# Two-layer transformer, 8 cores: second attention's scores in 32-row strips, two heads side by side, and four small moves

### Which function is being tuned?

```python
# x: (16, 512, 128) f32; layer 0, then layer 1
xn = layernorm(x)
x = x + causal_attention(xn, Q, K, V, W) + (silu(xn @ wg.T) * (xn @ wu.T)) @ wd.T     # 16 heads of 64, hidden 384
xn = layernorm(x)
# second attention: 16 heads of 8, no mask; the keys are a table of positions, the same for every head
q, v = heads(xn @ Wq.T), heads(xn @ Wv.T)
q = q * cos + rotate_half(q) * sin
k_pos = cos + rotate_half(ones) * sin                       # (512, 8)
p = softmax(einsum('bhid,jd->bhij', q, k_pos) * 8 ** -0.5)
attn = einsum('bhij,bhjd->bhid', p, v) @ Wo.T + bo
x = x + attn + mixture_of_8_experts(xn)                     # all experts computed, weighted by a top-2 routing
```

### Which lines change?

- In groups 1 to 7 of the second attention, the two matmuls of one `scores` call belong to two heads of a pair and to one key block each way, and every `scores` matmul reads only the 32 rows of its head. Group 0 keeps the order of its blocks and also reads only 32 rows. The exponentials write to where these blocks belong.
- `bo` is added to x in pieces of 128 columns on GpSimd: batch 0 behind heads 24 and 25 of layer 0, batch 1 after the strips of batch 1 are copied. Before, it was one instruction of 1,024 columns after the second norm.
- VectorE: the first norm's steps 0 to 2 go one place later; one step, not two, of the second norm follows each maximum; the reciprocal of a unit's second head comes ahead of `y_low`; the last head's scaling is done by VectorE; the hidden layer's last product comes ahead of `y_low` and of maximum 6.

```diff
@@ vector program, between the attentions
             ffn.vector_multiply(dve, 0, 1)
+            ffn.vector_multiply(dve, 0, 2)
+            at0.y_low(dve, at0.last)
             at1.vector_maxima(dve, range(6, at1.AHEAD))
-            at0.y_low(dve, at0.last)
-            ffn.vector_multiply(dve, 0, 2)
@@ gpsimd program
-                at0.normalise(pool, g)
+                if g < 2 * UNITS - 1:
+                    at0.normalise(pool, g)
@@ gpsimd_behind
+    elif g == 24:
+        w.wait_constants(pool)
+        at1.add_bias(pool, 0, range(0, 2))
+    elif g == 25:
+        at1.add_bias(pool, 0, range(2, NB))
@@ Attention0.vector_units
             self.c.beside.vector(dve, u, 3)
+            self.invert(dve, unit, 1)
+            if unit.number == UNITS - 1:
+                self.normalise(dve, 2 * UNITS - 1)
             if exists(unit - 1):
                 self.y_low(dve, unit - 1)
-            self.invert(dve, unit, 1)
@@ Beside
-    STEPS0 = {(0, 1): (0, 1, 2), (0, 3): (3, 4, 5), (1, 0): (6, 7, 8), (1, 3): (9, 10, 11), (2, 0): (12, 13)}
+    STEPS0 = {(0, 2): (0, 1, 2), (0, 3): (3, 4, 5), (1, 0): (6, 7, 8), (1, 3): (9, 10, 11), (2, 0): (12, 13)}
@@ Attention1
-    DOWN, NORM, NORM_FROM, NORM_AFTER_EACH = (0, 1), (0, 2), 22, 2
+    DOWN, NORM, NORM_FROM, NORM_AFTER_EACH = (0, 1), (0, 2), 22, 1
+    def blocks(self, group, s, half):
+        if group == 0:
+            return [(s, 2 * half + n) for n in range(2)]
+        return [(s // 2 * 2 + n, s % 2 * 2 + half) for n in range(2)]
@@ scores
-        for n in range(2):
-            key = 2 * half + n
-            mm = pe.matmul(self.s_bank[half][:, n * SEQ:(n + 1) * SEQ], self.c.keys[:, s, 1, key * P:(key + 1) * P],
-                           self.qmT[group % 2][:, :], start=True, stop=True)
+        for n, (head, key) in enumerate(self.blocks(group, s, half)):
+            rows = slice(head * STRIP, (head + 1) * STRIP)
+            mm = pe.matmul(self.s_bank[half][:, n * SEQ:(n + 1) * SEQ], self.c.keys[rows, head, 1, key * P:(key + 1) * P],
+                           self.qmT[group % 2][rows, :], start=True, stop=True)
@@ take_pair
-        wait(act, self.scored, 2 * GH * group + GH if pair else 2 * GH * (group - 1))
+        wait(act, self.scored, 2 * GH * (group - 1))
@@ exponentials
-        act.activation(self.probT[group % 2][:, s, 2 * half:2 * half + 2, :].rearrange("p k t -> p (k t)"),
-                       self.s_bank[half], ACT.Exp, scale=ROT_SCALE).then_inc(self.exp_done, 1)
+        (head, key), (last, _) = self.blocks(group, s, half)
+        probT = self.probT[group % 2]
+        out = probT[:, head, key:key + 2, :] if head == last else probT[:, head:last + 1, key, :]
+        act.activation(out, self.s_bank[half].rearrange("p (n t) -> p n t", n=2), ACT.Exp, scale=ROT_SCALE
+                       ).then_inc(self.exp_done, 1)
@@ add
-        dve.wait_ge(self.bias_added, 1)
+        dve.wait_ge(self.bias_added, b + 1)
@@ add_bias, new; Attention1.gpsimd calls it for batch 1 behind copy_strips, in place of the one addition
+    def add_bias(self, pool, b, tiles):
+        c = self.c
+        pool.wait_ge(c.norm1.normed_ready, NB * (b + 1))
+        for t in tiles:
+            x = c.x[:, b * NB + t, :]
+            op = pool.tensor_tensor(x, x, c.bo[:, :], ALU.add)
+        if tiles.stop == NB:
+            op.then_inc(self.bias_added, 1)
```

More of the change, by code:

```diff
@@ L377, in gpsimd_behind @@
         norm1.normalise(pool, 0, range(3, NB))
+    elif g == 24:
[3 more added lines that the diff above has]
+        at1.add_bias(pool, 0, range(2, NB))
     elif g == 26:
-        w.wait_constants(pool)
         pool.wait_ge(at1.cleared, 2)
@@ L763, in __init__ @@
             sem, ("max_done", "lo_done", "sums_inverted", "prob_ready", "y_lo_done", "z_added"))
+        self.last_prob_ready = sem("last_prob_ready")
         self.first_ready, self.first_hi, self.first_lo = map(sem, ("first_ready", "first_hi", "first_lo"))
@@ L842, in turn @@
         bank, keys = self.pT_bank[k], self.TURNS[k]
-        pe.wait_ge(self.prob_ready, g + 1)
+        if g == 2 * UNITS - 1:
+            pe.wait_ge(self.last_prob_ready, 1)
+        else:
+            pe.wait_ge(self.prob_ready, g + 1)
         wait(pe, self.pT_copied, 3 * (g - 1) + k + 1)
@@ L1034, in invert, with normalise @@
         dve.reciprocal(self.inv_total[j][:, :], self.total[j][:, :]).then_inc(self.sums_inverted, 1)
-    def normalise(self, pool, g):
+    def normalise(self, eng, g):
         j = g % 2
-        pool.wait_ge(self.sums_inverted, g + 1)
+        eng.wait_ge(self.sums_inverted, g + 1)
         for i in range(NB):
             prob = self.prob[j][i][:, :]
-            op = pool.tensor_scalar(prob, prob, self.inv_total[j][:, i:i + 1], 1.0, ALU.mult, ALU.mult)
-        op.then_inc(self.prob_ready, 1)
+            op = eng.tensor_scalar(prob, prob, self.inv_total[j][:, i:i + 1], 1.0, ALU.mult, ALU.mult)
+        op.then_inc(self.last_prob_ready if g == 2 * UNITS - 1 else self.prob_ready, 1)
     def y_low(self, dve, unit):
@@ L2010, in gpsimd @@
         c.norm1.normalise(pool, 1)
[L2011 to L2014, removed]
         for b in range(1, BATCH):
@@ L2019, in gpsimd @@
             self.copy_strips(pool, b)
+            self.add_bias(pool, b, range(NB))
             for group in range(b * NG, (b + 1) * NG):
```

### What does the profiler show before the change?

The page is one execution under the profiler, slowest core; times in us unless marked ns, Lnnn a source line. Parts: engine busy times, 40 slices in busy tenths (PEclk is TensorE's granted clock), DMA queues, the critical chain, the costliest instruction groups (busy, mean ns, idle before and its releaser), DMA issues.

```text
span 386.5 us, 8353 instructions; the slowest of 8 cores (383.1 to 386.5 us)
## 1 busy us (share of the span) xinstructions
PE 359.0 (93%) x2872; PEld 204.3 (53%) x2872; DVE 262.9 (68%) x732; ACT 280.6 (73%) x638; POOL 208.2 (54%) x313
## 2 busy tenths in 40 slices
PE   7979999999999999997887799999999899999995
PEld 7546666565676667665453142333334226666663
DVE  4787665576676766662789678878887415666666
ACT  1679999998987998998556466776775766556562
POOL 5588889888996673995731637010000004655551
PEclk9999999999999999999999899999999999999999
DMA  5646555543443433330000000000000000000000
GB/s 134 201 106 148 135 136 138 125 98 105 101 108 92 107 79 70 83 81 3 0 2 0 2 0 2 1 0 2 3 0 2 1 2 0 3 2 28 2 2 27
DMA packets 15257, 20.56 MB, mean 53 GB/s; under 512 B 2800, under 2 KB 9200, under 8 KB 15216
## 3 DMA queue, kind: packets, MB, share of 16 engines
q1 hardware_dynamic: 15072, 19.78, 21.3%
q10 hardware_dynamic: 144, 0.26, 0.2%
HBM read 7.71 MB, written 0.52 MB: 21 GB/s over the span
## 4 chain that ended last, share of the span: by engine, by line
PE 71%; DVE 14%; ACT 11%; issue 3%; POOL 1%; DVEq 0%; ACTq 0%; POOLq 0%
PE psum L1126 12%; PE psum L864 9%; PE psum L852 7%; PE psum L1677 7%; PE psum L1651 6%; PE psum L1137 5%; DVE at_neg_max L1865 5%; PE psum L1664 5%; PE psum L836 5%; PE psum L802 3%; ACT at_probT L954 3%; ACT at_prob L943 3%; PE psum L816 2%; DVE psum L1027 2%; PE psum L168 2%
## 5 line engine op out<-in xcount | busy, mean ns | idle before, releaser
L1865 DVE TENSOR_REDUCE at_neg_max<-psum 128x1 f32<-128x512 f32 x128 | 83.5, 685 | 18.9 <-PE psum L1651 18.6
L1041 POOL TENSOR_SCALAR at_prob<-at_prob,at_inv_total 128x128 f32<-128x128 f32 (+3 forms) x128 | 65.7, 531 | 32.9 <-DVE at_inv_total L1034 32.9
L1816 ACT ACTIVATE at_probT<-psum 128x1024 f32<-128x1024 f32 x64 | 62.6, 1022 | 25.7 <-PE psum L1664 25.5
L1027 DVE CUSTOM_DVE_ANT_0 psum<-psum,causal 128x512 f32<-128x512 f32 (+3 forms) x128 | 59.0, 523 | 31.2 <-PE psum L836 31.2
L943 ACT ACTIVATE at_prob<-psum,at_neg_max 128x512 f32<-128x512 f32 (+3 forms) x128 | 67.0, 550 | 11.2 <-DVE at_neg_max L1027 11.2
L1193 POOL TENSOR_TENSOR hidden_lo<-product,hidden_hi 128x512 f16<-128x512 f32 x33 | 37.6, 1158 | 39.1 <-ACT hidden_hi L1182 38.8
L1651 PE MATMUL psum<-keys,qT 128*128 128x512 f16 x128 | 45.3, 387 | 7.4 <-DVE at_neg_max L1865 6.5
L954 ACT ACTIVATE at_probT<-psum 128x512 f32<-128x512 f32 (+3 forms) x128 | 45.7, 454 | 1.1 <-PE psum L852 0.6
L852 PE MATMUL psum<-ident,at_prob 128*128 128x128 f32 x320 | 41.3, 276 | 2.8 <-POOL at_prob L1041 2.8
L1664 PE MATMUL psum<-at_qmT,keys 128*128 128x512 f16 x128 | 38.4, 385 | 4.4 <-ACT at_qmT L1783 2.8
L836 PE MATMUL psum<-at_key,at_query 128*128 128x128 f16 (+7 forms) x256 | 40.9, 299 | 0.3 <-ACT at_prob L943 0.2
(11 more groups left out here) (244 smaller groups left out, 786.4 us busy)
## 6 DMA issues: line engine op xcount, KB each, us to landing
at_key<-at_halves SPq DMA_DIRECT2D x60, 128.0 KB, 2.4
at_query<-at_halves SPq DMA_DIRECT2D x60, 64.0 KB, 2.0
loaded_moe<-in_moe SPq DMA_DIRECT2D x4, 512.0 KB, 4.4
loaded_moe_down<-in_moe_down SPq DMA_DIRECT2D x2, 512.0 KB, 4.2
keys<-in_keys SPq DMA_DIRECT2D x4, 256.0 KB, 3.2
loaded_qk<-in_qk SPq DMA_DIRECT2D x3, 256.0 KB, 9.5
loaded_v<-in_v SPq DMA_DIRECT2D x1, 512.0 KB, 3.7
loaded_w<-in_w SPq DMA_DIRECT2D x1, 512.0 KB, 9.4
```

The costliest lines, as they stand in the source:

```text
L1027: op = dve.tensor_tensor_reduce(out=self.place[i], in0=self.place[i], in1=mask, scale=-1.0, scalar=-MASKED, op0=ALU.add, op1=ALU.min, accu ...
L1041: op = pool.tensor_scalar(prob, prob, self.inv_total[j][:, i:i + 1], 1.0, ALU.mult, ALU.mult)
L1816: act.activation(self.probT[group % 2][:, s, 2 * half:2 * half + 2, :].rearrange("p k t -> p (k t)"), self.s_bank[half], ACT.Exp, scale=RO ...
L1865: dve.tensor_reduce(self.neg_max[group % 2][:, t, s:s + 1], self.max_bank[n % 2], AX_X, ALU.max, negate=True).then_inc(self.max_done, 1)
```

### How fast was the old version?

| what | value |
|---|---|
| time, median of 3 runs (lowest to highest) | 389.52 us (388.27 to 389.57) |
| profiled execution: time; span of its slowest core | 388.47 us; 386.5 us |
| busy PE, DVE, ACT, POOL | 359.0, 262.9, 280.6, 208.2 us |
| stretch 240 to 250 us: PE, DVE, ACT busy | 9.76, 8.52, 7.35 us |
| stretch 280 to 290 us: PE, DVE, ACT busy | 9.50, 8.70, 7.64 us |
| stretch 200 to 210 us: PE, DVE busy, granted clock | 8.04, 9.33 us, 1.00 |
| stretch 210 to 220 us: PE, DVE busy, granted clock | 7.09, 7.36 us, 0.83 |
| the last head of layer 0: exponentials end; VectorE's subtraction for yT_lo starts; its reciprocal starts; GpSimd's scaling ends | 177.94; 179.00; 179.61; 181.93 us |
| `scores` (L1664), 128 matmuls of 512 columns: busy, mean of one | 38.4 us, 385 ns |

### Did it help?

Change in run time: +0.49%.

| | before | changed |
|---|---|---|
| median of 15 runs each (lowest to highest) | 389.26 us (386.25 to 390.32) | 390.76 us (389.73 to 391.95) |
| ratio, 95% interval | | 1.0049 (1.003 to 1.0068) |
| span of the slowest core in the profiled execution | 386.5 us | 388.7 us |
| span of the quickest core | 383.1 us | 383.1 us |
| busy PE, DVE, ACT, POOL | 359.0, 262.9, 280.6, 208.2 us | 361.1, 264.0, 281.1, 207.1 us |

The kernel became about 0.5% slower; 7 us less had been forecast.

A forecast was written before the change was run, and what follows sets the result against it. TensorE was taken as busiest in the second attention, with VectorE close behind and bounding much of the gain. Score pairs 4.5 + bias addition 1.8 + earlier product 0.5 + scaling 0.3 = about 7 us, giving 382.5 us, range 378.5 to 387 us.

The forecast's parts named there:

- The bound: Second attention: TensorE busiest (9.5 to 9.8 of each 10 us), VectorE close behind; TensorE sheds about 12 us, mostly not reaching the end.
- Score pairs: Second attention, groups 1 to 7: a pair costs about 0.22 us, not 0.43 us; 4 to 5 us over some 28 steps.
- The bias addition: GpSimd's 2.34 us addition made VectorE's tiny cast beside it take 1.99 us; moving it gives back 1.8 us.
- The earlier product: Hidden layer's last product no longer waits behind the subtraction: first scores up to 1 us sooner, perhaps half kept.
- The last head's scaling: Scaling (2.05 us on GpSimd) starts earlier on VectorE but delays the values' projection: 0.3 us net.
- Reciprocals and norm steps: The earlier reciprocals and respaced norm steps stay off the path: near nothing.
- The lower end of the range: Second attention: if steps shrink by the full 0.43 us, 11 us go; the range's lower end was 378.5 us.
- The way to a slower end: Strips run one after another and a gappy TensorE gets less clock over 60 us: about 396 us; slower 0.04.

### Why was the prediction wrong?

The main cause of the measured 390.76 us against 389.26 us: the scores of the first group, which became 32-row matmuls, let TensorE's granted clock fall to 0.50 on three of the eight cores for 10 to 14 us between 207 and 228 us of the span, and on a fourth for about 3 us. That cost the slowest core 4.7 us (its stretches there against those of a core at full clock), and the time is that of the slowest core. With all 128 rows in group 0 alone, and everything else of the change kept, no core fell in the second attention and the kernel took 386.1 to 387.9 us. With strips only from group 2 on it took 386.37 us, 0.8% less than before.

Two steps of the prediction failed. It priced a pair of score matmuls at 0.22 us instead of 0.43 us and counted 4 to 5 us for that; the measured price is 0.32 us with another 0.11 us on the max score beside it, and a core at full clock gained about 0.4 us. And it gave the clock no term in the sum; the clock then cost the slowest core 3 us more than before (4.69 us against about 1.64 us). The first took away the gain, the second made a loss of it.

Point by point:

- **The bound.** The prediction called TensorE the busiest engine with VectorE close behind, and expected TensorE to shed 12 us, most of which would not reach the end. The time covered by scores did fall by 11.4 us, but TensorE was not relieved by that: at full clock, over the 20 steps behind the fifth value step, it was busy 66.11 of 70.32 us, and 67.65 of 70.73 us before. A core at full clock ended at 383.1 us, as before.
- **Score pairs at 0.22 us instead of 0.43 us, 4 to 5 us in all.** The pairs do overlap, but the term was about ten times too large. Between scores and max scores TensorE now goes from 128 rows to 32 and back, which costs about 0.10 us each time. So a pair and a max score together hold TensorE for 0.64 us (twice 0.32 us), as before (0.43 + 0.21 us). With the max scores in strips too, on a core at full clock, the pair cost 0.22 us and its neighbour started 0.01 us behind; even then the 20 later steps took 69.6 us instead of 70.3 us, with VectorE's reductions at 27% of the chain of waits instead of 15%. Measured at full clock: 0.42 us in the 20 steps, 0.53 us in the last ones, where there are no max scores, 0.12 us in the first pairs of group 1, and minus 0.64 us in group 0, whose scores have no partner and only pay for the change of rows.
- **The bias addition, 1.8 us.** Read rightly, and for one kind of core only. On the slowest core before, VectorE's small cast took 1.99 us beside the bias addition, and 1.81 us of that stood on the chain; with the bias added elsewhere, a core whose clock fell for the same 3.4 us lost 1.50 us, where that one had lost 3.45 us. But on a core at full clock the cast took 0.18 us already before, and the bias addition began 1 us after it, so there the move gave nothing. The gain is in the slowest core's time, and the longer fall of the clock covered it. The Trainium skill, SBUF — State Buffer, Who interferes with whom, says that a cast of VectorE and a GpSimd instruction can block each other wholly; the trace of the slow core (1.99 us beside 2.34 us of GpSimd) agrees. Whether they meet depends on how late the core is.
- **The earlier product, half of 1 us.** The first scores came 0.98 us sooner behind the start of the hidden layer, as forecast. With all rows in the scores the stretch behind them was 20.57 us instead of 19.77 us, so 0.80 us went back; VectorE does the same work there in another order, but which piece of it costs the 0.80 us was not isolated. About 0.2 us was left.
- **The last head's scaling, 0.3 us.** From the last value matmuls inside layer 0's attention to the hidden layer it took 7.85 us and takes 7.62 us: right.
- **Reciprocals and norm steps, near nothing.** Missed by about 0.9 us. In every kernel with the moves, the first value matmuls of layer 0 come later (31.0 us on average in the changed kernel, 30.1 us before, 29.9 us with strips alone). In the changed kernel two tiny scalings of the norm (4 columns each) took 1.07 and 0.60 us beside a GpSimd subtraction and stood ahead of the split of a query and key tile, which began at 23.81 us instead of 22.63 us. That this is the whole of the 0.9 us is argued from the rows and not isolated by a run; falls of the clock between 21 and 32 us, which come on top on some cores of these kernels, were not priced either.
- **The lower end of the range.** It was said that 11 us go if the steps shrink by the full 0.43 us. 28 steps of 0.43 us and the other terms (1.8, 0.5 and 0.3 us) make about 15 us. The slip had no bearing on the outcome.
- **The way to a slower end.** The prediction named it: a TensorE with gaps is granted less clock. It got the place and the direction, but gave it 4 chances in 100 and tied it to strips that would not overlap and to 60 us of the stage. In truth the pairs overlap, and the trigger lies in the one group that has none. The clock of 0.83 in one row of the slowest core was treated as a remote risk, while it was already there before and decided which core was slowest. In the comparison runs the slowest core before spans 387.1 to 388.1 us beside quickest cores of 382.8 to 383.6 us, so about 4 us separated them in each; in the traced run the clock and the cast that collided behind it make up 3.45 us of that.

How the slowest core came to end 2.2 us later (388.7 us against 386.5 us): at full clock the change gave about nothing, the clock cost 3.05 us more, the collision of the cast (1.81 us) was gone, and this core reached the hidden layer 1.0 us behind the quickest, where the slowest before was level with it.

How the parts of the change add up: with the moves and the new order of blocks, but all 128 rows, the kernel took 387.33 us against 389.47 us. The terms counted for them at full clock (0.2 + 0.2 us, less some 0.9 us) do not make that; what does is that no core fell in the second attention of that kernel's trace, and that the cast cannot meet the bias addition there. Adding strips from group 2 on gave another 1 us. Adding them to groups 0 and 1 as well brought the fall back, longer than before, and of these group 0 is the one that does it.

That fewer rows at work, and not the cost of changing between 32 and 128, bring the fall, is supported by the kernel with the max scores in strips as well: it has fewer such changes and fewer all-row matmuls, and its clock fell on all cores, on two for over 70 us, for 408 to 410 us. And with 33 max scores computed twice on all rows, the clock stayed at 1.00 in the second attention though all strips were in use. The Trainium skill, TensorE: Matmul & The Clock Gate, What's actually happening, says that the clock is throttled by default and that activity releases it; the traces agree as far as they go, but busy time alone does not order them: with group 0's scores on 32 rows the clock fell behind 9 us in which TensorE was busy for 6.93 us, and with the same 512 columns on 128 rows it stayed up behind 6.49 us. How the chip weighs rows was not measured. Left open too is which of the moves took away the fall of the kernel before, and why some cores fall and others, with the same program, do not.

### What carries over to other kernels?

Compare all cores before pricing anything from the slowest: a term that exists only on the core with the fallen clock may come after the fall, and is worth something only as long as the slowest core falls. Before making matmuls smaller in rows in a stretch where TensorE already has idle time, ask what keeps its clock there, and look at the granted clock of every core afterwards; use strips where TensorE is otherwise dense, and only where a partner runs beside them. Price a change between 128-row and 32-row matmuls (about 0.10 us here), and count how often the schedule alternates: if the neighbours keep all rows, two changes eat the 0.21 us that a pair saves.

### What did the runs show of the hardware?

- Two 32-row matmuls in different strips take 0.39 us together, as one does, and hold TensorE for 0.22 us if their neighbours are in strips, and 0.32 us if those have all rows.
- TensorE's clock fell from 2.4 to 1.2 GHz at about 214 us with TensorE 71 to 88% busy from 204 to 213 us (2.14 to 2.65 of each 3 us), and stayed up with it 64 to 83% busy (1.93 to 2.49 of 3 us) when group 0 had all 128 rows. The same strips in the later groups left the clock at 1.00.
- Two cores of the same program with the same busy times can differ in clock: 6.93 us of 9 us ahead of the fall on core 6, 6.98 us on core 0, which kept its clock.
- At half clock TensorE was busy 3.00 and 2.55 of 3 us from 216 to 222 us, and the clock still stayed at 0.50. 32-row matmuls in the first group alone decided between 386 and 391 us, and without the moves strips cost 8 us.
- VectorE's cast of 8 columns took 0.18 us alone and 1.99 us beside a GpSimd addition of 2.34 us.
